# Scan penalties in PSUM, a 16th gathered block, and adding transfers shared out anew in a four-layer graph network

## What was changed

The number of gathered ("light") blocks goes from 15 to 16. By the formulas above it, gathered groups go from 70 to 74 a pass, groups of scatter-adds from 150 to 146, and dense blocks from 34 to 33, still in nine chunks, the last of one block instead of two. Gathered groups in the three passes stand 2.4 units apart instead of 2.5. `MERGES` is set anew. In `edge_max` ScalarE, which had read the penalties only to sum them, now copies them in pieces into two PSUM buffers (sums still taken on the first reading), and VectorE's scans run over pieces (5 in layer 1, 2 in layer 2) with the penalty read from PSUM instead of bf16 in SBUF. The copied row of logits has three slots instead of two.

```diff
-LIGHT = 15
+LIGHT = 16
 HEAVY = NB - LIGHT
 NEAR_TILES = LIGHT * (E + CYCLE * (P - 1)) // (CYCLE * P)
 NEAR = -(-NEAR_TILES // (2 * GT)) * 2
 FAR = GROUPS - NEAR
-FIRST_FAR = 80
+FIRST_FAR = 78
 SEGMENTS = ((0, FIRST_FAR), (FIRST_FAR, FAR))
 DENSE = -(-HEAVY // CB)
...
-MERGES = ((2, 5, 64, 9), (2, 3, 54, 11))
+MERGES = ((4, 13, 48, 9), (4, 4, 54, 10))
 assert FAR % 2 == 0
...
-            places = near_by(12, 2.5)
+            places = near_by(12, 2.4)
...
-            LROW = area[0:TH, 12 * GT - 2:12 * GT, :]
+            LROW = area[0:TH, 12 * GT - 2:12 * GT + 1, :]
...
-                    wait(ac, S(f"stored{slot % 2}"), 16 * runs * (turn * (RING // 2) + slot // 2))
-                    ac.activation(LROW[:, slot % 2, :], lrow[slot % 2][0:TH, 0:P], ACT.Copy).then_inc(S("lcopied"), 1)
+                    wait(ac, S(f"stored{q % 3}"), 16 * runs * (q // 3))
+                    ac.activation(LROW[:, q % 3, :], lrow[slot % 2][0:TH, 0:P], ACT.Copy).then_inc(S("lcopied"), 1)
...
-                        sp.dma_start(by_group[q, :, 0, :], LROW[:, slot % 2, :]).then_inc(S(f"stored{slot % 2}"), 16)
+                        sp.dma_start(by_group[q, :, 0, :], LROW[:, q % 3, :]).then_inc(S(f"stored{q % 3}"), 16)
                     else:
                         for t in range(GT):
-                            sp.dma_start(by_group[q, t], LROW[t * H:(t + 1) * H, slot % 2, :]
-                                         ).then_inc(S(f"stored{slot % 2}"), 16)
+                            sp.dma_start(by_group[q, t], LROW[t * H:(t + 1) * H, q % 3, :]
+                                         ).then_inc(S(f"stored{q % 3}"), 16)
...
-                for s in range(2):
-                    sp.wait_ge(S(f"stored{s}"), 16 * runs * (GROUPS // 2))
+                for s in range(3):
+                    sp.wait_ge(S(f"stored{s}"), 16 * runs * (-(-(GROUPS - s) // 3)))
...
-            assert L % 2 == 0
-            unread = G[:, :, :, :].rearrange("p r t d -> p (r t d)").bitcast(BF16)[:, 0:L // 2]
+            pieces = 5 if H > 1 else 2
+            size, room = L // pieces, 3 * 512
+            assert L % 2 == 0 and L % pieces == 0 and size <= room
...
-            sums_of_pens = [ends[:, 4 + i:5 + i] for i in range(4)]
+            sums_of_pens = [ends[:, 4 + i * pieces:4 + (i + 1) * pieces] for i in range(2)]
+            turns = [(flip, full, k) for flip in (False, True) for full in (False, True)
+                     for k in (reversed(range(pieces)) if flip else range(pieces))]
...
-            def sum_pens():
-
-                ac.wait_ge(S("opens1"), 16 * H)
-                for i, cols in enumerate(HALVES):
-                    wait(ac, S("pens"), i)
-                    ac.activation(unread, opens[:, cols], ACT.Copy, accum_out=sums_of_pens[i]).then_inc(S("pens"), 1)
-                ac.wait_ge(S("closes"), 16 * H)
-                for i, cols in enumerate(HALVES):
-                    ac.wait_ge(S("pens"), 2 + i)
-                    ac.activation(unread, closes[:, cols], ACT.Copy, accum_out=sums_of_pens[2 + i]).then_inc(S("pens"), 1)
-
+            def put_pens(pens):
+
+                for n, (flip, full, k) in enumerate(turns):
+                    if flip:
+                        ac.wait_ge(S("closes"), 16 * H)
+                    else:
+                        ac.wait_ge(S(f"opens{((k + 1) * size - 1) // (L // 2)}"), 16 * H)
+                    wait(ac, S("scanned"), n - 1)
+                    given = (closes if flip else opens)[:, k * size:(k + 1) * size]
+                    more = {} if full else {"accum_out": sums_of_pens[flip][:, k:k + 1]}
+                    ac.activation(pens[:, n % 2, 0:size], given, ACT.Copy, **more).then_inc(S("pens"), 1)
+
+            def carried(flip, lines):
 
                 last = run[:, 0:1] if flip else run[:, L - 1:L]
-                ve.wait_ge(S("pens"), 2 + 2 * flip)
-                go(ve, lambda: ve.tensor_tensor(ends[:, 1:2], sums_of_pens[2 * flip], sums_of_pens[2 * flip + 1], ALU.add))
+                go(ve, lambda: ve.tensor_reduce(ends[:, 1:2], sums_of_pens[flip], AX_X, ALU.add))
                 go(ve, lambda: ve.tensor_copy(ends[:, 0:1], last))
...
-                with ExitStack() as ps:
-                    lines = psum(ps, "lines", [P, 3 * P])
-                    for n in range(2):
-                        go(pe, lambda: pe.matmul(lines[0:1, n * P:(n + 1) * P], ends[:, n:n + 1], ident[:, :],
-                                                 start=True, stop=True))
-                    go(ve, lambda: ve.tensor_copy(row[0:1, 0:2 * P], lines[0:1, 0:2 * P]))
-
...
+                for n in range(2):
+                    go(pe, lambda: pe.matmul(lines[0:1, n * P:(n + 1) * P], ends[:, n:n + 1], ident[:, :],
+                                             start=True, stop=True))
+                go(ve, lambda: ve.tensor_copy(row[0:1, 0:2 * P], lines[0:1, 0:2 * P]))
...
+            def scans(pens, lines):
+
+                for n, (flip, full, k) in enumerate(turns):
+                    turn = (lambda t: t[:, ::-1]) if flip else (lambda t: t)
+                    at = slice(k * size, (k + 1) * size)
+                    data, pen = turn(run[:, at]), turn(pens[:, n % 2, 0:size])
+                    at_end = k == (pieces - 1 if flip else 0)
+                    if at_end:
+                        initial = ends[:, 2:3] if full else -BIG
                     else:
-                        go(ve, lambda: ve.tensor_copy(carry[:, 1:P], state[:, 0:P - 1]))
-                    go(ve, lambda: ve.memset(first[1], -BIG))
-                    go(pe, lambda: pe.matmul(lines[:, 2 * P:2 * P + 1], carry, ones[0:1, 0:1], start=True, stop=True))
-                    go(ve, lambda: ve.tensor_copy(ends[:, 2:3], lines[:, 2 * P:2 * P + 1]))
-
-            def scans():
-                for i, cols in enumerate(HALVES):
-                    ve.wait_ge(S(f"run{i}"), 16)
-                    ve.wait_ge(S(f"opens{i}"), 16 * H)
-                    go(ve, lambda: ve.tensor_tensor_scan(run[:, cols], opens[:, cols], run[:, cols],
-                                                         run[:, L // 2 - 1:L // 2] if i else -BIG, ALU.add, ALU.max))
-                carried(False)
-                go(ve, lambda: ve.tensor_tensor_scan(run, opens, run, ends[:, 2:3], ALU.add, ALU.max))
-                ve.wait_ge(S("closes"), 16 * H)
-                go(ve, lambda: ve.tensor_tensor_scan(run[:, ::-1], closes[:, ::-1], run[:, ::-1], -BIG, ALU.add, ALU.max))
-                carried(True)
-                for i in (1, 0):
-                    data, pen = (t[:, HALVES[i]][:, ::-1] for t in (run, closes))
-                    go(ve, lambda: ve.tensor_tensor_scan(data, pen, data, ends[:, 2:3] if i else run[:, L // 2:L // 2 + 1],
-                                                         ALU.add, ALU.max))
-                    sp.wait_ge(chain[0].sem, chain[0].n)
-                    sp.dma_start(in_dram[:, HALVES[i]], run[:, HALVES[i]]).then_inc(S("maxima"), 16)
+                        initial = run[:, at.stop:at.stop + 1] if flip else run[:, at.start - 1:at.start]
+                    if not flip:
+                        ve.wait_ge(S(f"run{(at.stop - 1) // (L // 2)}"), 16)
+                    wait(ve, S("scanned"), n)
+                    ve.wait_ge(S("pens"), n + 1)
+                    if full and at_end:
+                        ve.wait_ge(chain[0].sem, chain[0].n)
+                    ve.tensor_tensor_scan(data, pen, data, initial, ALU.add, ALU.max).then_inc(S("scanned"), 1)
+                    if not full and k == (0 if flip else pieces - 1):
+                        ve.wait_ge(S("scanned"), n + 1)
+                        carried(flip, lines)
+                    if flip and full and at.start <= L // 2 < at.stop or flip and full and not k:
+                        half = 1 if k else 0
+                        sp.wait_ge(S("scanned"), n + 1)
+                        sp.dma_start(in_dram[:, HALVES[half]], run[:, HALVES[half]]).then_inc(S("maxima"), 16)
 
...
-            sum_pens()
-            scans()
+            with ExitStack() as ps:
+                pens = psum(ps, "pens", [P, 2, room])
+                lines = psum(ps, "lines", [P, 3 * P])
+                put_pens(pens)
+                scans(pens, lines)
             sp.wait_ge(S("maxima"), 32)
             end()
```

More of the change, by code:

```diff
@@ L2002, in load_pens @@
                                  close_d[0:TILES * P].rearrange("(c n) -> c n", c=chunks)).then_inc(S("closes"), 16)
-            def sum_pens():
-                ac.wait_ge(S("opens1"), 16 * H)
-                for i, cols in enumerate(HALVES):
-                    wait(ac, S("pens"), i)
-                    ac.activation(unread, opens[:, cols], ACT.Copy, accum_out=sums_of_pens[i]).then_inc(S("pens"), 1)
-                ac.wait_ge(S("closes"), 16 * H)
-                for i, cols in enumerate(HALVES):
-                    ac.wait_ge(S("pens"), 2 + i)
```

(43 more changed lines are left out.)

## What the kernel has to compute

```python
# layer 0: GATv2 twice, with 8 heads of 16 and then 1 head of 64 (self loops added)
e = leaky_relu(xl[src] + xr[dst], 0.2)
logits = einsum('ehc,hc->eh', e, att)
m = segment_max(logits, dst)
ex = exp(logits - m[dst])
out = segment_sum(xl[src] * (ex / segment_sum(ex, dst)[dst])[..., None], dst)
# layer 1: one graph convolution with weights, then a layer norm
out = segment_sum(norm[:, None] * xw[row], col)
# layer 2: edge features; layer 3: three graph convolutions, each
out = segment_sum(xw[src] * norm[:, None], dst) + b
```

## Baseline

| | us |
|---|---|
| median of 3 runs (range) | 8334.46 (8321.62 to 8353.76) |
| the profiled execution, its time | 8336.3 |
| its span | 8334.5 |
| TensorE busy | 6401.7 (77%) |
| VectorE busy | 3740.6 (45%) |
| ScalarE busy | 2142.8 (26%) |
| GpSimd busy | 4670.0 (56%) |
| GpSimd gathers, L1352, 840 of them | 794.8 busy |
| GpSimd scatter-adds into the adjacency, L1114, 600 of them | 1018.2 busy |

### Its profile

How to read it: one execution, slowest core, us unless ns; L and a number is a source line. 1 busy time by engine, 2 the same in 40 slices (tenths; PEclk the granted TensorE clock), 3 DMA queues, 4 the chain that set the end, 5 groups by cost and what they waited for, 6 DMA issues and landing times. The chain is left out here.

```text
span 8334.5 us, 123429 instructions
## 1 busy us (share of the span) xinstructions
PE 6401.7 (77%) x35774; PEld 5145.1 (62%) x35774; DVE 3740.6 (45%) x13008; ACT 2142.8 (26%) x6966; POOL 4670.0 (56%) x4391
## 2 busy tenths in 40 slices
PE   2688788856766988878786887576666779989898
PEld 2567677745655776666675886466666744544545
DVE  5334343148963444311588335344444543333333
ACT  3222222227951222222597002111111220000000
POOL 2455555558875555555687552666666426366363
PEclk8777777778977877878898999677777889999999
DMA  5566654356742333322554764444444547877777
GB/s 198 160 195 198 193 180 130 107 101 132 143 75 62 79 77 75 73 59 61 63 76 54 252 225 154 112 124 122 122 122 122 114 140 258 282 247 259 253 269 243
DMA packets 904056, 1232.21 MB, mean 148 GB/s; under 512 B 230601, under 2 KB 640861, under 8 KB 890407
## 3 DMA queue, kind: packets, MB, share of 16 engines
q1 hardware_dynamic: 607544, 887.00, 33.7%
q0 software_dynamic: 207392, 219.55, 14.5%
q10 hardware_dynamic: 88428, 117.57, 4.1%
HBM read 987.45 MB, written 237.38 MB: 147 GB/s over the span
## 5 line engine op out<-in xcount | busy, mean ns | idle before, releaser
L1033 POOL DMA_INDIRECT ACC<-table,TABS x1760 | 1686.7, 958 | 1509.1 <-DMA kept<-ACC 885.0
L1352 POOL DMA_INDIRECT BUF<-table,TABS x840 | 794.8, 946 | 816.2 <-DMA table<-ACC 274.5
L1033 POOL DMA_INDIRECT BUF<-table,TABS x880 | 867.8, 986 | 607.5 <-issue 310.8
L1114 POOL DMA_INDIRECT adjacency<-TABS x600 | 1018.2, 1697 | 267.6 <-issue 233.9
L1885 DVE SCALAR_TENSOR_TENSOR BUF<-BUF,TABS,wspread 128x128 bf16<-128x128 f32 (+1 forms) x600 | 324.2, 540 | 1338.3 <-issue 1165.0
L1809 PE MATMUL picked<-ident,ACC 128*128 128x128 f32 (+1 forms) x3520 | 824.7, 320 | 39.4 <-issue 38.2
L1802 PE MATMUL picked<-ident 128*128 128x128 f32 x3520 | 685.5, 341 | 155.2 <-issue 141.1
L1802 PEld LDWEIGHTS picked<-ident 128*128 128x128 f32 x3520 | 561.7, 235 | 303.4 <-issue 299.4
L2177 PE MATMUL asum<-BUF 128*128 128x144 f32 x3520 | 562.1, 305 | 165.4 <-DVE BUF L2155 126.0
L1808 PE MATMUL picked<-G,OH 128*128 128x128 f32 (+1 forms) x2352 | 572.5, 330 | 123.0 <-DVE G L1785 63.5
L1809 PEld LDWEIGHTS picked<-ident,ACC 128*128 128x128 f32 (+1 forms) x3520 | 614.7, 204 | 54.1 <-issue 53.6
(11 more groups left out here) (407 smaller groups left out, 11307.5 us busy)
## 6 DMA issues: line engine op xcount, KB each, us to landing
TABS<-adjacency SPq DMA_DIRECT2D x272, 512.0 KB
BUF<-in_edge_pair SPq DMA_DIRECT2D x880, 128.0 KB
BUF<-adjacency SPq DMA_DIRECT2D x102, 1024.0 KB
BUF<-adjacency SPq DMA_DIRECT2D x204, 512.0 KB
adjacency<-zeros ACTq DMA_DIRECT2D x44, 1792.0 KB
G<-adjacency SPq DMA_DIRECT2D x136, 512.0 KB
kept<-ACC SPq DMA_DIRECT2D x220, 272.0 KB
G<-kept SPq DMA_DIRECT2D x220, 272.0 KB
```

The costliest lines, as they stand in the source:

```text
L1033: po.indirect_dma_start(rows[:, slot, j, 0:width], None, tab, bass.IndirectOffsetOnAxis(ap=SRC[:, q * GT + j:q * GT + j + 1], axis=0)).the ...
L1114: po.indirect_dma_start(adj_flat, bass.IndirectOffsetOnAxis(ap=PLACE[:, k:k + 1], axis=0), TOTAL[:, k:k + 1], None, compute_op=ALU.add).th ...
L1352: po.indirect_dma_start(R[:, q % deep_ring, j, :], None, table, bass.IndirectOffsetOnAxis(ap=SRC[:, k:k + 1], axis=0)).then_inc(S(f"gather ...
```

## Forecast, written ahead of the run

Nothing shortens the work making up most of the span, so the terms are small; VectorE bounds the maxima stage. The sum +8 - 6 - 12 - 8 - 2 = -20 us gives about 8314 us, range 8268 to 8354 us.

## Timing with the edit

New time over old: 1.0042, so close to no change.

The kernel after takes 8368.57 us (median of 30 runs, 8342.49 to 8408.68) against 8335.4 us for the kernel before in the same comparison: a ratio of 1.0042, with a 95% interval of 1.0032 to 1.0051. It is slower by about 33 us; 8314 us was predicted, in a range of 8268 to 8354 us. The change of 0.4% lies in the band within 0.5%, to which the prediction gave a chance of 0.58, but it goes the other way than the 20 us of gain that its terms add up to. The profiled executions stand as far apart, 8364.6 us against 8334.5 us.

A forecast was written before the change was run, and what follows sets the result against it.

The forecast's parts named there:

- the 20 us of gain that its terms add up to: Whole kernel: +8 for maxima, -6 sums, -12 three passes, -8 mixed pass, -2 third slot, giving -20 us.
- The three passes: Last three dense passes: one destination block fewer, four gathered groups more; 4 us gained a pass, 12 in all.
- 16 more products, about 4 us: Each of the three last passes: cost of added products, set against the cheaper last chunk.
- a last chunk that falls from 24.58 to about 12 us: Each of the three last passes: the last chunk, 24.58 us for two blocks, was to fall to about 12.
- the 16 added gathers: Three last passes: 16 more gathers of 0.94 us each a pass, part of the 8 us returning as waits for gathers.
- nearly level: Three last passes: GpSimd and TensorE's pace nearly equal, so part of 8 us returns as gather waits, leaving 4 a pass.
- The mixed pass: Mixed pass: 8 us of gain counted, listed with the dense passes' loss of a block and gain of four groups.
- The maxima: Maxima stages: 6 us lost in layer 1, 2 us in its small twin; scans in 20 pieces behind a first copy.
- The sums: Sums stage: 48 groups instead of 64 free GpSimd in the last quarter; ScalarE and VectorE busy, so perhaps 6 us gained.
- about 480 us, near the length of the stage: Sums stage: how long 64 groups of scatter-adds hold GpSimd; 48 leave it free in the last quarter.
- The third slot: Third slot for turned logits: gives about 2 us.
- The way named as the strongest to a slower time: Layer 1 maxima: PSUM scans still block GpSimd, 31 of 52 scatter-adds left, adding 56 us; kernel about 8362 us.

## Looking back

### Why the prediction was wrong

**The main cause.** Beside the products with the dense adjacency, which TensorE takes in units of one load (1.7 us each: three take 5.15 us in the chain of waits before), GpSimd gathers groups of four tiles of edges, and a constant says how many units TensorE does for each group. The change adds four groups to a pass and lowers that constant from 2.5 to 2.4, while GpSimd takes 5.9 us a group at each spacing that was tried. In the second of the three last passes, from one group's first gather to the next one's, it takes 5.91 us with 70 groups at 2.5, and with 74 groups 5.88 us at 2.4, 5.81 at 2.0 and 5.90 at 2.5. From the first gather until VectorE takes up the last group the pass takes 432 us with 70 groups and 455 us with 74; with 74 groups at a spacing of 2.0 it takes 449 us, and at 2.5 it takes 458 us. What the spacing does decide is how much TensorE gets done meanwhile. By the program 29 of 213 units were left behind the last group before the change, and of 207 units 20 at 2.4, 49 at 2.0 and 13 at 2.5; from there to the next pass's first gather it takes 84 us before, 66 us at 2.4, 118 us at 2.0 and 58 us at 2.5. The three passes took 1544.6 us before, 1560.9 after, 1704.7 at 2.0 and 1536.0 at 2.5. With the spacing alone put back to 2.5 in the changed kernel it took 8332.29 us, 1.0004 of before (0.9988 to 1.002), where the change as made gave 1.0042 (1.0032 to 1.0051). With the 16th block and its spacing of 2.4 put alone into the kernel before, it took 8346.4 us, 1.0030 of before (1.0015 to 1.0045). So most of the loss is in the block at its spacing. With the block at 2.5 the three passes no longer lose; the mixed pass still does, as told below.

**The three passes: 12 us of gain predicted, 16 us of loss measured.** The step that failed was the price of the four added groups: "16 more products, about 4 us", set against a last chunk that falls from 24.58 to about 12 us, and of the 8 us left only a part going back as waits for gathers. It named the 16 added gathers, at the 0.94 us for which GpSimd is busy with each, but gave them no term of their own beside those waits. The products are not what a group costs. GpSimd does one gather in 1.25 us from start to start (0.95 us and 0.3 us between), 5.0 us a group, and stops for some 3 us after every 12 to 16 gathers, which makes 5.9 us. Four groups lengthen the gathered part of the second pass by 22.8 us, and as TensorE gets only 2.4 units a group beside them, just 17.8 us come off behind it: 5 us of loss a pass, 15 in the three, where 4 us of gain a pass were forecast. The forecast had GpSimd and TensorE "nearly level" and took the halved last chunk as a gain; it should have summed the pass as groups times GpSimd's pace plus what is left for TensorE. The last chunk did get cheaper, from 23 us to about 9 between the last two dense adds.

**The mixed pass: 8 us of gain predicted, 16 us of loss measured.** The prediction gives the 8 us without a working of its own. The step that failed is the end of the pass: it does not ask where the last gathered group falls. At an unchanged spacing of 1.3 it moves from unit 95 of 111 to unit 100 of 108. VectorE takes up the finishing of 44 blocks only behind it, about 20 us, and in its program order the next dense chunk comes after that; TensorE waits 11.1 us. With a spacing of 1.2 the wait is gone and the pass takes 554.5 us instead of 564.9. One execution's mixed pass with 16 blocks and this spacing took 555.8 us too, so the size is less certain than the wait: 564.9, 564.6, 555.8 and 563.9 us in four kernels with 16 blocks, 549.0, 557.8 and 544.8 us in three with 15, which is 12 us between the means. The wait of 11.1 us stands in all four of the former and in none of the latter.

**The maxima: 8 us of loss predicted, 19 us measured.** The mechanism was right. A scatter-add of GpSimd takes 4.18 us on average in the stage where scans read two inputs from SBUF, the longest 14.98 us, as long as one whole scan; it takes 1.64 us on average with one of the inputs in PSUM. This agrees with the Trainium skill, "SBUF — State Buffer", section "SBUF: two separate sides", which says that a VectorE operation with two SBUF inputs, if it starts first, holds a port pair that it shares with GpSimd for the whole instruction, against a GpSimd operation that reads SBUF. The size was off. The first scan starts 5.2 us later in the stage (33.7 us instead of 28.5), as VectorE now waits 5.3 us for ScalarE's first copy, and the 20 pieces take 3 us more than the uncut scans (62.9 us against 59.9), since each scan costs 0.2 us beyond its columns. Reading from PSUM costs nothing that shows, and no later piece of layer 1 waits for its copy. With the PSUM part alone the two stages took 113.5 and 35.6 us (105.9 and 34.1 before); with 13 and 4 groups of scatter-adds they took 119.4 and 39.6. GpSimd sends the last of the 13 groups' scatter-adds at 1902.0 us, 5.5 us after the last scan ends, and the stage ends behind it. So half of the 19 us is the cut-up scans and half the added groups.

**The sums: 6 us of gain predicted, 26 us measured.** The length of the 64 groups, "about 480 us, near the length of the stage", was read and not followed up. The last add of VectorE was at 2387.4 us, but GpSimd's last scatter-add of the 64 groups started at 2402.2 us. VectorE sat idle for 19.6 us until all engines were through, and the tail's 9 groups started only at 2408.5:

```profile
2407.25 0.56 DVE L2231 TENSOR_SCALAR st<-ACC 128x392 f32<-128x392 f32 x1 [19.56 <-PEq L89]
```

With 48 groups GpSimd is done at about 2280 us, the last add starts at 2378.7 and the tail's scatter-adds at 2381.0. In other kernels with 48 or 50 groups the stage took 550 to 554 us, so some 20 us of the 26 belong to the change; with 64 groups left it took 572.4 us in another execution. This gain and the 19 us lost in the maxima cancel: the added groups cost about 10 us in the two stages of maxima, 16 groups fewer in the sums save about 20, and the cut-up scans take back the other 9.

**The third slot: 2 us of gain predicted, none shown.** Layer 1's logits were 12.9 us shorter and layer 2's 22.2 us longer. With three slots layer 1's took 1616 to 1644 us and layer 2's 1558 to 1578; with two 1620 to 1642 and 1556 to 1568. So the two differences between the profiled executions of before and after lie within what executions vary by, and nothing of the slot can be read from them.

The way named as the strongest to a slower time, scans from PSUM that still block GpSimd, did not happen, though its 8362 us lie close to the 8368.57 us measured.

### What to carry to other kernels

Where two engines feed one loop, price an added item by the engine that goes at a pace of its own, here GpSimd at 5.9 us a group, and not by the engine that looks busiest; then ask how much of the other's work fits beside it. A constant that spaces work out ("every 2.4 units") is part of the cost of any change in counts, and moving it can be worth more than the change: 0.1 unit was worth 25 us over the three passes here, of which 11 us are work brought in beside the gathers and 14 us are shorter turns between passes, whose cause was not tested. Look at what stands behind the last item in program order, since shortening the rest of a pass pushes it into the end.

### What was not expected of the hardware

GpSimd's gathers come in bursts. In the second pass of the kernel before, 280 gathers have 19 pauses of 2 to 4.5 us. All of them stand ahead of a group's first gather, most 12 or 16 gathers apart. After a pause the gather starts 5.5 to 11 us (once 23 us) after the product that frees its buffer slot has ended, so the slot was free before the pause began and is not what it waits for. With the spacing of 2.0, where TensorE asks for the gathers sooner, the pauses stay, every 16 gathers and 3.3 us long. The profile puts most of them down to transfers of this queue or its table:

```profile
L1352 POOL DMA_INDIRECT BUF<-table,TABS x888: 939/945/1052, 6808.7 to 8285.3; - x178
its engine sat idle before it (us, times) until:
  DMA table<-ACC: 260.1, 2
  issue: 249.5, 795
  DMA table<-BUF: 223.9, 48
  PE turned L1390: 77.4, 43
```

This is the view of that line in the kernel after; the two waits of `table<-ACC` and one of 91 us of `table<-BUF` are those for the pass's table, the other 47 are pauses, and some 20 more pauses stand under `PE turned`. What the pauses wait for was not tried and stays open; they are what makes 5.0 us a group into 5.9.

The turn from one pass to the next hangs on the last store of rows, and how long it takes varies: 15.8 us from its issue to the first gather in the kernel after, 11.5 us before, 5.2 us with the spacing of 2.5, each behind the first pass. With 2.5 and 16 blocks both turns are that short (5.2 and 5.3 us); in the 14 turns of the other seven kernels it is 11.3 to 16.3 us. Of the 25 us that this spacing won, the stretches from the last gathered group to the last dense add gave 14.5 us in all; the two turns gave another 14 us (12.6 and 12.4 us from the last dense add to the next gather, against 21.5 and 17.6 us), and the gathered parts took 4 us back. The DMA engines were busy for 0.85 of the time behind the second pass's last gathered group there, against 0.95 in the kernel after; whether the store lands sooner for that was not tested.
